# One kernel, one change: attention of a four-row hybrid network written out as 64 steps

**Profile.** One profiled execution on the slowest core, in us unless ns is written; L12 is line 12 of the kernel. 1 busy time (PEld: TensorE's weight loads), 2 busy tenths in 40 slices (PEclk: granted clock), 3 DMA queues, 4 the chain that ended last, 5 costly groups with the idle time before them and its releaser, 6 DMA issues. The chain is left out here.

```text
span 1059.3 us, 16149 instructions
## 1 busy us (share of the span) xinstructions
PE 852.0 (80%) x5596; PEld 668.8 (63%) x5596; DVE 635.7 (60%) x1520; ACT 440.1 (42%) x947; POOL 223.1 (21%) x188
## 2 busy tenths in 40 slices
PE   3578988978989849979927687797797789697995
PEld 2334444434444238979926576796797689587995
DVE  3667677677587345534475666666656643664555
ACT  1255655745746714323314154254244223252331
POOL 1202431351454432512210000000000000233220
PEclk9779989989989959989966679989989979799998
DMA  6900370171065765149143000000000000844615
GB/s 186 295 0 1 127 252 2 53 243 83 0 248 188 243 269 223 62 135 338 55 141 160 1 1 1 1 1 0 0 0 2 1 1 2 344 187 131 242 73 174
DMA packets 44954, 118.23 MB, mean 112 GB/s; under 512 B 5652, under 2 KB 28204, under 8 KB 39392
## 3 DMA queue, kind: packets, MB, share of 16 engines
q1 hardware_dynamic: 41824, 109.44, 29.2%
q0 software_dynamic: 3072, 8.03, 2.1%
HBM read 69.96 MB, written 47.87 MB: 111 GB/s over the span
## 5 line engine op out<-in xcount | busy, mean ns | idle before, releaser
L647 DVE TENSOR_REDUCE attn_nm<-banks 128x2 f32<-128x1024 f32 x128 | 152.5, 1218 | 43.4 <-PE banks L814 43.0
L518 ACT ACTIVATE attn_pt<-banks 128x512 f32<-128x512 f32 x256 | 141.0, 595 | 54.1 <-PE banks L861 50.6
L861 PE MATMUL banks<-attn_qp,attn_kp 64*128 64x512 f32 x256 | 109.7, 500 | 18.9 <-ACT attn_pt L518 9.3
L861 PEld LDWEIGHTS banks<-attn_qp,attn_kp 64*128 64x128 f32 x256 | 44.9, 197 | 93.1 <-ACT attn_pt L518 69.5
L814 PE MATMUL banks<-attn_kp,attn_qp 64*128 64x512 f32 x256 | 85.9, 507 | 13.5 <-DVE attn_nm L647 8.1
L1072 ACT ACTIVATE moe_sil<-banks 128x256 f32<-128x256 f32 (+1 forms) x96 | 36.7, 383 | 135.9 <-PE banks L123 135.2
L121 PE MATMUL banks<-ssm_ft_hi,ssm_w_hi 128*128 128x256 f32 x256 | 77.4, 302 | 17.4 <-DVE ssm_work L1748 17.2
L1082 DVE TENSOR_TENSOR moe_hid<-moe_sil,banks 128x256 f32<-128x256 f32 (+1 forms) x96 | 40.0, 418 | 65.9 <-ACT moe_sil L1072 65.2
L122 PE MATMUL banks<-ssm_ft_lo,ssm_w_hi 128*128 128x256 f32 x256 | 73.9, 289 | 0.0
L123 PE MATMUL banks<-ssm_ft_hi,ssm_w_lo 128*128 128x256 f32 x256 | 73.8, 288 | 0.0
L873 PE MATMUL banks<-attn_pt,attn_v 128*32 128x512 f32 x512 | 73.6, 649 | 0.2 <-ACT attn_pt L518 0.2
(11 more groups left out here) (325 smaller groups left out, 2455.6 us busy)
## 6 DMA issues: line engine op xcount, KB each, us to landing
moe_expert_hi<-split_experts SPq DMA_DIRECT2D x14, 704.0 KB, 6.5
moe_expert_lo<-split_experts SPq DMA_DIRECT2D x14, 704.0 KB, 8.1
attn_raw<-in_wexp SPq DMA_DIRECT2D x9, 1088.0 KB, 6.9
split_experts<-split_first_hi SPq DMA_DIRECT2D x5, 1088.0 KB, 8.8
split_experts<-split_first_lo SPq DMA_DIRECT2D x5, 1088.0 KB, 11.0
moe_expert_hi<-split_experts SPq DMA_DIRECT2D x14, 384.0 KB, 8.4
moe_expert_lo<-split_experts SPq DMA_DIRECT2D x14, 384.0 KB, 9.6
split_experts<-split_second_hi SPq DMA_DIRECT2D x4, 1088.0 KB, 9.2
```

The costliest lines, as they stand in the source:

```text
L518: act.activation(pt[:, s % 3, a, :], ps_sc[:, a % 2, :], ACT.Exp, scale=HD ** -0.5).then_inc(exp_done, 1)
L647: dve.tensor_reduce(nm[:, qt, 2 * i:2 * i + 2], ps_ring[:, ring.slot(phase, units[n]), :, :], AX_X, ALU.max, negate=True).then_inc(emptied ...
L861: pe.matmul(ps_sc[:, a % 2, :], kp[rows, g, P * kt:P * (kt + 1)], qp[rows, 2 * g + a // 2, :], start=True, stop=True).then_inc(sc_filled, 1)
```

**Old kernel.**

- time, median of 3 runs: 1070.1 us (1069.25 to 1071.42)
- profiled execution: its time / its span: 1061.7 / 1059.3 us
- busy TensorE, VectorE, ScalarE, GpSimd: 852.0, 635.7, 440.1, 223.1 us
- granted TensorE clock, mean: 0.898
- maxima: 128 reductions on VectorE: 152.5 us, 1218 ns each
- exponentials: 256 on ScalarE: 141.0 us, 595 ns each
- score matmuls: 256 on TensorE: 109.7 us busy
- weighted values on TensorE: 73.6 us busy

**Task.**

```python
q, k = _apply_rope(q, cos, sin), _apply_rope(k, cos, sin)   # 16 query heads, 8 key heads, 16 wide
...
scores = jnp.einsum('bhsd,bhtd->bhst', q, k_e) * inv_sqrt_d
...
probs = jax.nn.softmax(scores.astype(jnp.float32), axis=-1)
out = jnp.einsum('bhst,bhtd->bhsd', probs, v_e)
...
return out @ wo
```

**Modification.** All 64 steps are written out, with waits on constants. The row maxima come two a step (three in the first two steps); a row's first ten come in the last five steps of the row before. The next row's preparation is spread over the steps 0 to 15, and the last row's outputs over the steps 2 to 8 of the next one. The projection of 128 tokens at a time uses the bank of the small jobs instead of the ring. The values have two buffers, so that they are no longer copied twice; the weighted values are computed in two halves of 256 queries. All packs are emptied by ScalarE. The row statistics read the input itself instead of a copy.

```diff
+class Slots:
+
+    def __init__(self, size, steps=None):
+        self.size, self.names, self.owners, self.steps = size, [], [], steps or {}
+
+    def add(self, name, owner):
+        assert name not in self.names
+        self.names.append(name)
+        self.owners.append(owner)
+
+    def slot(self, name):
+        return self.names.index(name) % self.size
+
+    def filled(self, name):
+        return self.names.index(name) + 1
+
+    def emptied(self, name):
+
+        i = self.names.index(name)
+        o = self.owners[i]
+        return o, self.steps.get(o, 1) * self.owners[:i + 1].count(o)
+
+    def wait_emptied(self, eng, sems, name):
+        o, n = self.emptied(name)
+        eng.wait_ge(sems[o], n)
+
+    def wait_free(self, eng, sems, name):
+        i = self.names.index(name)
+        if i >= self.size:
+            self.wait_emptied(eng, sems, self.names[i - self.size])
...
-        v = sb("v", [P, TB, NKV, 32])
+        v = sb("v", [P, 2, TB, NKV, 32])
...
-        EARLY = {13: (0, 1), 14: (2, 3), 15: (4, 5, 6, 7)}
-        LATE = ((), (8, 9))
...
-        END = {0: ("at0",), 1: ("at1",), 2: ("wo0", "wo1")}
...
-        NORM, SCALE, TURN, PROJECT, KEYS, PARTS = 3, 4, 5, (6, 8), (7, 9), 11
-        PACKED = {10: ("k0",), 12: ("q0", "q1"), 15: ("q2",)}
-        PACKED_LAST = ("k1", "q3")
...
-            with eng.Fori(0, B - 1) as b:
-                body(("body", b), b, False)
...
+        def units_at(T):
+
+            b, s = divmod(T, STEPS)
+            ns = []
+            if b < B:
+                if b == 0 and s < 2:
+                    ns = [(0, 8 + 3 * s + i) for i in range(3)]
+                elif 10 + 2 * s < 4 * UNIT:
+                    ns = [(b, 10 + 2 * s), (b, 11 + 2 * s)]
+                elif s >= 11 and b + 1 < B:
+                    ns = [(b + 1, 2 * (s - 11)), (b + 1, 2 * (s - 11) + 1)]
+            return ns
...
+        ring = Slots(2)
+        misc = Slots(1, {"rot": 2})
...
+                for r, blocks in ((1, range(0, 3)), (2, range(3, 6)), (3, range(6, len(BLOCKS)))):
+                    for t in range(TB):
+                        rotation_sums(r, t)
+                        key_low_parts(r, t)
+                    if r + 1 < B:
+                        power(r + 1)
+                    pool.wait_ge(q_low, 2 * TB * r + TB)
...
+                statistics(1)
+                for n in range(UNIT):
+                    maxima(0, n)
+                    if n == 1:
+                        scale_rows(1)
+                spare_rows(0, 0)
...
+                def project(r, t):
+                    misc.wait_free(pe, m_emptied, f"qkv{r}_{t}")
+                    if t == 0:
+                        ring.wait_emptied(pe, emptied, f"xt{r}")
+                    at = P * t
+                    for k in range(KD):
+                        ins = product(pe, ps_m[:, :], (xt_h[:, k, at:at + P], xt_l[:, k, at:at + P]),
+                                      (w_h[:, k, :], w_l[:, k, :]), k == 0, k == KD - 1)
+                    ins.then_inc(m_filled, 1)
...
+                def weighted_values(T, half):
+                    b, s = divmod(T, STEPS)
+                    g, kt = s // TB, s % TB
+                    if half == 0:
+                        if s == 0:
+                            pe.wait_ge(v_copied, TB * (b + 1))
+                            pe.wait_ge(ones_set, 2)
+                        if kt == 0 and T > 0:
+                            pe.wait_ge(ot_copied, T // TB)
+                        pe.wait_ge(exp_done, 4 * T + 4)
+                    qs = slice(S // 2 * half, S // 2 * (half + 1))
+                    for a in range(4):
+                        ins = pe.matmul(ps_pv[32 * a:32 * a + 32, qs], v[:, b % 2, kt, 2 * g + a // 2, :],
+                                        pt[:, T % 3, 2 * (a % 2) + a // 2, qs],
+                                        start=(kt == 0 and half == 0), stop=(kt == 3 and half == 1))
+                    if half == 1:
+                        ins.then_inc(pv_done, 1)
...
+                for t in range(TB):
+                    project(0, t)
+                pe.wait_ge(ones_set, 2)
+                pack(0, "k0")
+                pack(0, "q0")
+                score_rows(0, 0)
+                score_rows(0, 1)
+                pack(0, "q1")
+                score_rows(0, 2)
+                score_rows(0, 3)
+                pack(0, "k1")
+                score_rows(0, 4)
+                score_rows(0, 5)
+                pack(0, "q2")
+                score_rows(0, 6)
+                score_rows(0, 7)
+                pack(0, "q3")
+                requery(0, 0, 0)
+                requery(0, 0, 1)
...
+                def step(T):
+                    b, s = divmod(T, STEPS)
+                    r = preparing(T)
+                    us = units_at(T)
+                    if b < B:
+                        score(T, 0)
+                        for u in us[0:1]:
+                            score_rows(*u)
+                        score(T, 1)
+                    if 2 <= T < LONG + 2:
+                        weighted_values(T - 2, 0)
+                    if s == 0 and 0 < b < B:
+                        pack(b, "k1")
+                    if s == 1 and r is not None:
+                        project(r, 0)
+                    if s == 2 and b > 0:
+                        outputs(GROUPS * b - 1)
+                    if s == 3 and b < B:
+                        requery(b, 1, 0)
+                    if s == 4 and b > 0:
+                        attended(b - 1, 0)
+                    if s == 5 and r is not None:
+                        project(r, 2)
+                    if s in (6, 10, 14) and b < B:
+                        outputs(GROUPS * b + (s - 6) // 4)
+                    if s == 7 and b < B:
+                        requery(b, 2, 0)
+                    if s == 8 and r is not None:
+                        pack(r, "k0")
+                    if s == (8 if b < B else 5) and b > 0:
+                        projected_out(b - 1, 0)
+                    if s == 11 and b < B:
+                        requery(b, 3, 0)
+                    if s == 15 and r is not None:
+                        requery(r, 0, 0)
+                    if b < B:
+                        score(T, 2)
+                        for u in us[1:2]:
+                            score_rows(*u)
+                        score(T, 3)
+                    if 2 <= T < LONG + 2:
+                        weighted_values(T - 2, 1)
+                    if s == 0 and r is not None:
+                        turn(r)
+                    if s == 1 and r is not None:
+                        project(r, 1)
+                    if s == 2 and 0 < b < B:
+                        pack(b, "q3")
+                    if s == 3 and b < B:
+                        requery(b, 1, 1)
+                    if s == 4 and b > 0:
+                        attended(b - 1, 1)
+                    if s == 5 and r is not None:
+                        project(r, 3)
+                    if s == 7 and b < B:
+                        requery(b, 2, 1)
+                    if s == (8 if b < B else 5) and b > 0:
+                        projected_out(b - 1, 1)
+                    if s == 9 and r is not None:
+                        pack(r, "q0")
+                    if s == 10 and r is not None:
+                        pack(r, "q1")
+                    if s == 11 and b < B:
+                        requery(b, 3, 1)
+                    if s == 13 and r is not None:
+                        pack(r, "q2")
+                    if s == 15 and r is not None:
+                        requery(r, 0, 1)
+                    for u in us[2:]:
+                        score_rows(*u)
+
+                for T in range(LONG + DRAIN):
+                    step(T)
```

More of the change, by code:

```diff
@@ L60, in w2 @@
         return tuple(t[:, W13:WB].rearrange("p (i d) -> p i d", i=3) for t in (self.hi, self.lo))
[L63 to L116, removed]
 def product(pe, out, a, b, first, last):
@@ L257, in attention_stage @@
[L257 to L260, removed]
+        w_loaded, wo_loaded, c_loaded = sem("w_loaded"), sem("wo_loaded"), sem("c_loaded")
+        x_loaded = [sem(f"x_loaded{b}") for b in range(B)]
+        set_up, ones_set, w_act, w_split, nhalf_set = (
+            sem("set_up"), sem("ones_set"), sem("w_act"), sem("w_split"), sem("nhalf_set"))
@@ L305, in attention_stage @@
[L305 to L316, removed]
@@ L318, in rows @@
-        def rows(eng, body):
-            with eng.Fori(0, B - 1) as b:
-                body(("body", b), b, False)
-            body(("last", B - 1), B - 1, True)
-        FIRST = ("first", 0)
+        SCALED = {"in_out": (0, 1), "w1": (2,), "w3": (2,)}
+        STEPS, UNIT = 16, 8
+        GROUPS = STEPS // TB
+        LONG = B * STEPS
+        DRAIN = 7
+        HEADS_A, HEADS_B = slice(0, 12), slice(12, NH)
+        def units_at(T):
[9 more added lines that the diff above has]
+            return ns
```

(208 more changed lines are left out.)

722 lines of the change are left out of this document (276 added, 446 removed).

**Effect.** Faster: a run takes 1.0% less time than it did.

| | before | after |
|---|---|---|
| median of 6 runs each | 1070.25 us | 1055.67 us (1052.09 to 1065.8) |
| ratio, 95% interval | | 0.9899 (0.9854 to 0.9943): 10.8 us less; between the medians 14.6 us |
| the same pair in a later call (11 and 6 runs) | 1071.25 us | 1059.76 us, ratio 0.9905 (0.9876 to 0.9933): 10.2 us less; between the medians 11.5 us |
| profiled execution: time / span | 1061.7 / 1059.3 us | 1065.8 / 1064.0 us |
| busy TensorE, VectorE, ScalarE, GpSimd | | 849.0, 640.6, 444.8, 224.6 us |

The changed kernel is faster by 1%, where 2% was forecast. Executions of one kernel differ by up to 14 us, and the first trace of each kernel is of an unusual execution, on opposite sides, so that these two show a loss of 5 us, while the second traces (spans 1067.6 and 1054.7 us) are of usual ones.

A forecast was written before the change was run, and what follows sets the result against it. The prediction took TensorE as the limit of the attention stage, though idle for 30 of 220 us. It summed 22 us of idle time plus 6 at the start less 5 to 23 us, giving 1047 us, between 1028 and 1066.

The forecast's parts named there:

- half of TensorE's 43 us of idle time: In the 64 attention steps: half of TensorE's some 43 us idle over 313 us comes back, 22 us.
- the weighted values in halves: In the attention: 256 more matmuls with their weight loads, estimated to cost 5 us more.
- 18.3 us before the score matmuls: In the attention steps: TensorE idle time with nothing visible waited for, as loop counters in every wait would give.
- the step that failed: Ahead of the first step: packing overlaps about five of ten maxima, at 1.2 us each, some 6 us gained.
- GpSimd's chain: At the attention's end: weight splits finish at 378.0 us; expected to follow the earlier steps, else takes some gain.
- The strongest way to slower: Twenty jobs a row share one bank: 0.5 us stall each, 40 us over four rows, about 1085 us; slower 0.14.

**Why the prediction was right in direction and too large.**

**The gain in the steps: the size came, but not from where it was counted.** The prediction counted half of TensorE's 43 us of idle time in the steps as won, less 5 us for the weighted values in halves, 17 us in all. Between the traces of usual executions the 64 steps fell from 320.9 to 300.1 us, by 20.8. But TensorE's idle time did not come back: it was 42.1 us and is 41.9. Of it, waits that ended with ScalarE fell from 23.0 to 14.8 us, and those that ended with VectorE rose from 19.1 to 26.6. What fell is TensorE's busy time, from 278.8 to 258.1 us, which the prediction took as given except for the halves (they cost what it said: the weighted values rose from 77.1 to 82.9 us). So the step that counted on idle time failed, and that the sum came near is luck.

Two things stand behind the shorter busy time. Different jobs run beside each other more: added up job by job their busy times rose from 377 to 382 us while the engine's fell (the profile models when a matmul ends, so this is rough). And the mean granted clock over the steps rose from 0.90 to 0.96; 7.5 of the 20.8 us lie in the last row alone, 65.0 us at 0.81 before and 57.6 us at 1.00 after. The kernel before did that row in 58.1 us in an execution in which it was granted 0.96, so these 7.5 us are a matter of the clock, and why it fell there no run shows.

The prediction also read 18.3 us before the score matmuls, in which nothing visible was waited for, as part of that idle time, such as loop counters in every wait would give. All of them stand before weight loads, which run beside other matmuls; before the matmuls themselves there was none. What waits on constants are worth by themselves no run shows.

**The main cause of the gain** is that the row maxima no longer come in a burst at the row boundary. The step that held the burst and the repacking of the next row took 17.2 to 18.6 us and takes 5.2 to 5.6, 37.0 us less over three rows. The step before it took 13.5 us more, and the other steps of these rows, which took over the work, 10.1. With the burst put back alone, the kernel took 1088.9 us, 29 us more than the changed kernel and 17 more than the kernel before; In that step 21.3 of the 37.0 us came back, and TensorE was idle for 58.0 us in the steps, at a granted clock of 0.89. So the rest of the change, with the two losses that follow counted in, was no gain by itself.

**The start: the step that failed.** The prediction said that packing would overlap about five of the ten maxima and bring the first step 6 us forward. The first exponential went from 56.7 back to 63.8 us, 7 us later, an error of 13 us, larger than the whole shortfall of 10. The prediction had read the move of the projections into one bank as a matter of the steps, where other work fills the waits. Ahead of the first step nothing else can run: TensorE waited 1.5 us for each rotation, and the four blocks took 14.9 to 16.2 us instead of 7.8. The last of them took 0.63 us for 512 columns in one trace, as at the lower of TensorE's two levels, 1.2 GHz, and 0.40 in the other, as before; so the clock was the smaller part. With four banks for these projections alone the first exponential started at 57.5 us, and the kernel was some 6 us faster by the ratios to the kernel before (0.9845 against 0.9905, with overlapping intervals). The overlap itself gave nothing: in that run a pack and two maxima units still took 4.0 us in turn.

**What was missing: VectorE held by GpSimd.** The prediction followed GpSimd's chain only as something that might end late. The change lets GpSimd start its blocks after the first twelve heads' low parts, so its 4.8 us subtractions met the low parts of the other four: the step before the last of the first two rows took 9.9 and 10.4 us instead of 3.3, 13.7 us in all, in which TensorE was idle for 7.9. The prediction had put this wait at nothing. The Trainium skill's page "SBUF — State Buffer", section "Who interferes with whom", states that a VectorE instruction with two SBUF inputs contends with a GpSimd instruction that reads SBUF, that copies and casts can too, and that the one that comes first keeps the shared pair for its whole length. By that, a hold of up to one subtraction is what must be expected, and the traces agree: 4.81 us against a subtraction of 4.79, and 1.37 with the subtraction in four pieces of 1.27 to 1.35. The same page says that tensor_reduce never contends on trn2; the 128 maxima, which read PSUM, took 1.21 to 1.23 us in all these traces. Cutting the subtraction into four was worth some 6 us by the ratios as well (0.9846). Moving it later, by the old wait, showed no gain, for it met other instructions there.

**The sum.** Predicted were 23 us; 10 to 11 were measured by the ratios, 11 to 15 between medians. In the usual traces the steps gave 3.8 us more than was forecast, the start 13 less, and the end of the stage took 1.0. With both losses treated, by four banks and by pieces, the kernel is 21.6 us faster than the one before. That is close to the forecast, but not by its sum: the overlap at the start still gives nothing, and of TensorE's idle time in the steps 39.3 us are left.

**The strongest way to slower** was that twenty jobs a row in one bank would each cost TensorE 0.5 us. It came true only at the start: in the steps TensorE waited for a rotation to free that bank for 4.6 us in all, not for 40, and its idle time as a whole did not grow. That GpSimd's earlier start alone costs the changed kernel its time was a theory that fell: with the earlier start undone the time stayed at 1057.8 us. The loss goes with the length of GpSimd's instructions and with what stands beside them.

**The end of the stage.** The prediction expected GpSimd's chain of splits to follow the steps. It does, nearly: the next stage starts 2.1 us after the last output instead of 1.4, and 4.9 us after it once both losses are treated. In both it starts 1.5 us after GpSimd's last store has landed. That is the next limit.

**What to carry to other kernels.**

A shared buffer that is cheap in the steady state can be dear in the prologue, where nothing else fills the wait: cost the start by itself, and give it the banks that are idle there. When work of one engine is moved, look at what runs beside it on the others: here a 0.2 us instruction of VectorE waited for as long as GpSimd's longest instruction, 4.8 us, so long instructions of a side job are worth trying in pieces. A burst at a loop boundary costs more than its own length; two units a step instead of ten at the boundary were worth 29 us here, more than the whole change. And a forecast that counts idle time should be checked against idle time: here it stayed the same while the kernel got faster.

**What the runs showed of the hardware.**

The same program, with its first 312 us alike within 0.3 us, took 58.1 or 65.0 us for its last row of attention as TensorE's granted clock in that row was 0.96 or 0.81. The times go with it: the kernel before took 1060 to 1066 us where the mean granted clock was 0.889 to 0.899, and 1068 to 1074 us where it was 0.879 to 0.888. A single trace of each kernel can so show a loss where the times show a gain. VectorE's holds by GpSimd, up to 4.8 us for an instruction of 0.2, appear as busy time in the profile, not as a wait: they are found by comparing the shortest and the longest of one line.
